# Eight instructions and one PSUM bank re-placed in an eight-core graph-convolution kernel

## The chip, the cores and the metric

One Trainium2 chip, all 8 cores. Each core runs the same program on its own 4 of the 32 samples; nothing passes between cores. The time is that of the slowest core, in device microseconds (us), as the median of several runs.

## The reference, cut to what matters

```python
h = relu(layernorm(x))                       # x: (32, 256, 1024), norm over the last axis
# the graph of _construct_adj: every column joined to the 8 "hub" columns (those with the
# 2nd to 9th largest column mean of h) and to itself; hubs are joined to all
g   = relu(aggregate(W1 @ h) + b1)           # W1 = adj, 256 x 256; g: (256, 1024) per sample
out = x + aggregate(W2 @ g) + b2             # W2 = adj as well
```

An ordinary column's aggregate is the mean over its own product and those of the 8 hubs; a hub's is the mean over all columns. So per sample the work is a normalisation, a first product with W, column sums that rank the hubs, a correction per row, a second product with W, and a correction of the 8 hub columns.

## The kernel before, in words

Samples are n = 0 to 3, their two blocks of 128 rows k (or m for the output side) = 0, 1. A tile (n, m) is 128 x 1024 floats. Every engine has an order written out by hand; semaphores join them. An engine executes its list in order, so that whatever waits holds up all that is listed behind it.

- **First stage.** DVE makes the mean and variance of the eight tiles (`bn_part`, L772; `bn_end`, `newton_a` to `shift`), two tiles interleaved; ACT makes the root (`std_dev`, L538) and the normalised tile (`h_tile`, L544). In the middle of that DVE list stands `bound_copy` (L767): it copies a scale from PSUM, which PE writes in `bound_all` (L1215). POOL's `scales` and PE's `sums` wait for the copy.
- **First product** (`gemm1`, L1176): samples 0 and 1 as float32, samples 2 and 3 as three float16 terms (high and low parts `h_split`). It fills three two-bank PSUM units (`ps_ring`) in turn; a unit is used again when `set_aside` (ACT L562, DVE L866) has copied the product to `g_f32`.
- **Column sums** (`colsum`, L1140) go to one bank `ps_cs`. When all eight tiles are in, DVE ranks the hubs (`rank`, L818 to L831), ACT copies the sums back (`colsum_back`, L532). `doubts` (L837 to L842) reads `ps_cs` again and sets flags for inputs with ties.
- **Correction.** `gather` copies the 8 hub columns of each product (sample 0 on ACT L631, samples 1 to 3 on POOL L326). `bias1` (DVE L853, L857) sums them to a bias, `g_tile` (ACT L577) makes g, `add_q` (sample 0, DVE L906) or `g_high` and `g_low` (samples 1 to 3: the high part on ACT L603 or DVE L913, the low part on DVE L920) make what the second product reads. `excess`, `hub_excess_of_mean` and `hub_value` make the hubs' own values, and `set_hubs` (POOL L457 and L468, ACT L587) writes them over the 8 hub columns; the last of these releases the sample's second product.
- **Second product** (`gemm2`, L1203): per tile two pieces of 512 columns, in the same three units; DVE's `output` (L931) scales each piece and adds x, and SP stores it.

PE's order is the table `PE_ORDER` (the last number of a `gemm1` or `gemm2` entry is its PSUM unit); ACT's, DVE's and POOL's are the lists of calls at L606, L935 and L478.

Of the kernel before, what the change touches and what calls it, by code (L numbers as in the profile page):

```python
# [7 lines left out]
def adjacency_gnn_kernel(nc, x, adj, b1, b2, out):  # L8
# [17 lines left out]
    ALU = mybir.AluOpType  # L26
# [5 lines left out]
    KT = S // P  # L32
# [20 lines left out]
    with ctx:  # L53
# [193 lines left out]
        def when_flagged(eng, body, flag=None):  # L247
# [3 lines left out]
            with eng.If_ne(flag, 0):  # L251
                for n in range(B):
# [7 lines left out]
                    ("gemm1_k1", 0, 0, 0), ("gemm1_k1", 0, 1, 1), ("colsum", 0, 1, KT),  # L260
                    ("gemm1_k0", 1, 0, 2), ("bound_all",), ("gemm1_k1", 1, 0, 2), ("colsum", 1),
                    ("gemm1_k0", 1, 1, 0), ("gemm1_k1", 1, 1, 0), ("colsum", 2), ("colsum", 3), ("sums",),
# [28 lines left out]
        SPARE = UNIT_OF["gemm2", B - 2, KT - 1]  # L291

        def place(n, m, cols):

            if cols.stop - cols.start < HALF and cols.stop == N:
                return ps_ring[SPARE][:, 0, 0:cols.stop - cols.start]
            start = cols.start % HALF
            return unit("gemm2", n, m)[:, cols.start // HALF, start:start + cols.stop - cols.start]
# [75 lines left out]
        def _(pool):  # L374
# [85 lines left out]
            def set_hubs(n, columns):  # L460
# [8 lines left out]
                ins.then_inc(s_hubset[n], 1)  # L469

            def add_bias2(n, m):
                pool.wait_ge(s_bias_t, 1)

                pool.wait_ge(s_h[n][m], 1)
                pool.tensor_scalar(x_sb[:, n, m], x_sb[:, n, m], 1.0, b2_t[:, m:m + 1], ALU.mult, ALU.add  # L475
                                   ).then_inc(s_xb[n][m], 1)
# [18 lines left out]
            hubs += [hub_registers(pool, 2)]  # L495
            set_hubs_f32(0, hubs[0])
            gather(pool, pool.tensor_copy, hubs[2], 2)
            hubs += [hub_registers(pool, 3)]
# [8 lines left out]
        def _(act):  # L507
# [14 lines left out]
            def weights_back():  # L522

                act.wait_ge(w_transposed, 1)
                nc.scalar.activation(w_t32[:, :, :].rearrange("p k s -> p (k s)"), ps_ring[2][:, 1], ACT.Copy
                                     ).then_inc(w_ready, 1)

            def colsum_back():
# [86 lines left out]
            std_dev(2, 0)  # L615
            h_tile(1, 1)
            set_aside(0, 0)
            std_dev(2, 1)
# [4 lines left out]
            h_tile(3, 0)  # L623
            h_tile(3, 1)
            h_high(3, 0)
            colsum_back()
            h_high(3, 1)
            set_aside(1, 0)
            q_values()
# [7 lines left out]
            g_tile(1, 1)  # L637
            g_high(1, 1)
            set_aside(3, 1)
            g_tile(2, 0)  # L640
            excess(1)
            g_tile(2, 1)
# [29 lines left out]
        def _(dve):  # L672
# [88 lines left out]
            def bound_inverse():  # L761
                cw.reach()
                V.reciprocal(bound_row[:, 3:4], bound_row[:, 2:3]).then_inc(s_bound_max, 1)

            def bound_copy():
                dve.wait_ge(s_bound_all, 1)
                V.tensor_copy(setup[:, LARGEST, :], ps_bound).then_inc(s_large, 1)  # L767

# [139 lines left out]

            def g_high(n, m):

                dve.wait_ge(s_q8, KT)
                dve.wait_ge(s_g[n][m], 1)
                V.tensor_scalar(g_split[:, n, 0, m], g_f32[:, n, m], q8[:, n, m:m + 1], None, ALU.add  # L913
                                ).then_inc(s_ghi[n][m], 1)

            def g_low(n, m):
# [37 lines left out]
            for tile, then in zip(TILES[2:], TILES[3:]):  # L954
                bn_part(*then, 0)
                inverse_std(*tile)
                if tile == TILES[3]:
                    bound_power()
                newton_a(*tile)
                if tile == TILES[4]:  # L960
                    bound_copy()
                bn_part(*then, 1)
                newton_b(*tile)
                if tile == TILES[3]:
                    bound_inverse()
                bn_end(*then)
                newton_c(*tile)
                shift(*tile)
                if tile == TILES[2]:
                    bound_largest()  # L970
            norm(*LAST)
            set_aside(0, 1)
            rank()
            set_aside(1, 1)
            bias1(0)
            excess(0)
            hub_excess_of_mean(0)
            set_aside(2, 1)
            add_q(0, 0)
            bias1(1)  # L980
            add_q(0, 1)
            hub_value(0)
            set_aside(3, 0)
            bias1(2)
            g_high(1, 0)
            g_low(1, 0)
            g_low(1, 1)
            hub_excess_of_mean(1)
            hub_value(1)
            doubts()  # L990
            output(0, 0, (0,))
            bias1(3)
            output(0, 0, (1,))
            g_low(2, 0)
            output(0, 1, (0,))
            g_low(2, 1)
# [112 lines left out]
        def _(pe):  # L1109
# [78 lines left out]
            def gemm2(n, m):  # L1188

                unit_free("gemm2", n, m)  # L1190

                if n in PRODUCT2_F32:
                    terms = [(w_t32[:, k], g_f32[:, n, k]) for k in range(KT)]
                else:
                    pe.wait_ge(w_ready, 1 + KT)
                    terms = [(w_t[:, w, k], g_split[:, n, l, k]) for k in range(KT) for w, l in TERMS]
                for cols in pieces(n, m):
                    if cols.stop - cols.start < HALF:

                        pe.wait_ge(s_o[n - 1][KT - 1], NH)  # L1200
# [119 lines left out]
```

## Time and profile before

| | |
|---|---|
| median of 3 runs (lowest, highest) | 73.74 us (73.44, 73.89) |
| the profiled execution: its own time | 73.91 us |
| its span on core 3, the slowest; the other cores | 72.0 us; 71.0 to 71.4 us |
| busy on that core | PE 62.2, DVE 55.1, ACT 46.4, POOL 31.9 us |
| first matmul of the first product | 10.3 us |
| PE between its last matmul of the first product and its first of the second | no wait, at 42.7 us |
| last matmul ends; last output piece on DVE ends | 67.0; 67.5 us |

The timeline gives each engine's instructions in order of time with start and length in us, an operation and its tiles; a bracket gives how long the engine stood idle before it, and what ended that. Matmul ends are modelled: eight records alone show a little longer than eight in a run.

### The profile page before, as it was taken

To read this page: it belongs to the slowest core of one execution; us is meant where nothing else is said; L and a number is where in the kernel's file an instruction comes from. 1 tells how busy PE (TensorE), PEld (TensorE's weight loads), DVE (VectorE), ACT (ScalarE), POOL (GpSimd) and SP (SyncE) were. 2 spreads that over 40 slices of the span, in tenths; PEclk is the share of its full clock that TensorE was granted. 3 is DMA by queue.
4 is the path that set the end of the run, shared out by engine and by line. 5 is a ranking of instruction groups with operands and counts; after the bars stand their busy time and mean duration, and the time that the engine had idled before them with its cause. 6 is when DMAs were issued, how large, how long until landed. Compare 5 with 4: busy or idle time off the path is not lost.

```text
span 72.0 us, 1200 instructions; the slowest of 8 cores (71.0 to 72.0 us)
## 1 busy us (share of the span) xinstructions
PE 62.2 (86%) x306; PEld 31.1 (43%) x306; DVE 55.1 (77%) x165; ACT 46.4 (64%) x90; POOL 31.9 (44%) x98
## 2 busy tenths in 40 slices
PE   1999949999999999799699999996999699999200
PEld 1899824444243443273344434441443344447000
DVE  4735698999919998489568986979999999976400
ACT  1600266748584679989899499999999999100000
POOL 5000003787607999997940062386403995000000
PEclk9999999999999999999999999999999999999997
DMA  0698999994000000000000000000060680899830
GB/s 0 187 206 252 341 337 321 323 309 200 5 9 0 0 0 0 0 0 0 0 9 0 0 0 0 0 0 0 9 273 18 246 330 11 323 394 357 295 101 9
DMA packets 3169, 8.76 MB, mean 122 GB/s; under 512 B 340, under 2 KB 856, under 8 KB 3160
## 3 DMA queue, kind: packets, MB, share of 16 engines
q1 hardware_dynamic: 3008, 8.52, 34.7%
q10 hardware_dynamic: 152, 0.13, 0.5%
q8 instruction: 4, 0.07, 0.4%
q14 instruction: 5, 0.04, 0.3%
HBM read 4.46 MB, written 4.19 MB: 120 GB/s over the span
## 4 chain that ended last, share of the span: by engine, by line
PE 31%; ACT 23%; DVE 20%; issue 9%; DMA 7%; POOL 1%; SPq 1%; ACTq 0%; DVEq 0%; POOLq 0%
PE ps_ring L1203 15%; PE ps_ring L1176 13%; DMA x_sb<-x 7%; ACT g_f L577 6%; ACT h_f L544 5%; DVE stats L772 5%; ACT g_f L562 3%; DVE h_f L931 3%; PE ps_cs L1140 3%; DVE g_split L920 2%; ACT gt L595 2%; ACT fv L532 2%; ACT g_split L603 2%; POOL g_split L468 1%; ACT h_split L550 1%
## 5 line engine op out<-in xcount | busy, mean ns | idle before, releaser
L1203 PE MATMUL ps_ring<-g_split,w_t 128*128 128x512 f16 (+1 forms) x78 | 15.9, 362 | 1.2 <-POOL g_split L468 1.2
L772 DVE BATCH_NORM_STATS2 stats<-x_sb 128x6 f32<-128x512 f32 x16 | 10.8, 681 | 2.0 <-DMA x_sb<-x 2.0
L931 DVE SCALAR_TENSOR_TENSOR h_f<-ps_ring,sc,x_sb 128x512 f32<-128x512 f32 (+1 forms) x17 | 11.4, 707 | 1.1 <-PE ps_ring L1203 1.0
L1203 PEld LDWEIGHTS ps_ring<-g_split,w_t 128*128 128x128 f16 x78 | 7.5, 97 | 9.7 <-issue 2.0
L544 ACT ACTIVATE h_f<-x_sb,nmr,rstd 128x1024 f32<-128x1024 f32 x8 | 9.9, 1240 | 2.1 <-DVE nmr L805 1.8
L1176 PE MATMUL ps_ring<-h_split,w_t 128*128 128x512 f16 x48 | 10.7, 379 | 0.6 <-ACT g_f L562 0.6
L435 POOL TENSOR_TENSOR h_split<-h_f,h_split 128x1024 f16<-128x1024 f32 x4 | 8.5, 2129 | 0.6 <-ACT h_split L550 0.4
L538 ACT ACTIVATE std<-meanvar,eps_t 128x1 f32<-128x1 f32 x8 | 2.4, 294 | 9.6 <-DVE meanvar L777 9.5
L1176 PE MATMUL ps_ring<-h_f,w_raw 128*128 128x512 f32 x16 | 7.4, 603 | 1.0 <-ACT h_f L544 1.0
L577 ACT ACTIVATE g_f<-g_f,bq,sc 128x1024 f32<-128x1024 f32 x6 | 7.4, 1230 | 1.1 <-DVE bq L857 1.1
L1176 PE MATMUL ps_ring<-h_f,w_t 128*128 128x512 f32 x16 | 7.7, 612 | 0.0
L920 DVE SCALAR_TENSOR_TENSOR g_split<-g_f,q,g_split 128x1024 f16<-128x1024 f32 x6 | 7.5, 1275 | 0.1
L1176 PEld LDWEIGHTS ps_ring<-h_split,w_t 128*128 128x128 f16 x48 | 4.6, 100 | 6.2 <-ACT g_f L562 1.1
L1203 PE MATMUL ps_ring<-g_f,w_t 128*128 128x512 f32 x16 | 7.1, 597 | 0.0
L603 ACT ACTIVATE g_split<-g_f,q 128x1024 f16<-128x1024 f32 x5 | 5.5, 1136 | 0.1
L326 POOL COPY hub_p<-g_f 128x2 f32 x24 | 4.3, 237 | 2.6 <-ACT g_f L562 2.6
L468 POOL COPY g_split<-u_split 128x4 f16 x24 | 3.1, 201 | 4.7 <-DVE g_split L920 3.7
L1247 PE MATMUL ps_ring<-ident 128*128 128x128 f32 x30 | 5.1, 340 | 0.1
L408 POOL TENSOR_SCALAR setup<-setup 128x1 f32<-128x1 f32 x2 | 0.5, 266 | 10.3 <-DVE setup L750 10.3
L475 POOL TENSOR_SCALAR x_sb<-x_sb,bias_t 128x1024 f32<-128x1024 f32 x4 | 4.5, 1119 | 1.3 <-ACT h_f L544 1.2
L1140 PE MATMUL ps_cs<-h_f,onehot 128*32 128x256 f32 x64 | 4.5, 387 | 0.5 <-ACT h_f L544 0.5
L1247 PEld LDWEIGHTS ps_ring<-ident 128*128 128x128 f32 x30 | 4.8, 250 | 0.3 <-DVE rows_used L713 0.3
(116 smaller groups left out, 88.5 us busy)
## 6 DMA issues: line engine op xcount, KB each, us to landing
x_sb<-x SPq DMA_DIRECT2D x7, 512.0 KB, 10.0
out<-h_f SPq DMA_DIRECT2D x6, 512.0 KB, 3.0
out<-h_f SPq DMA_DIRECT2D x3, 256.0 KB, 3.1
x_sb<-x SPq DMA_DIRECT2D x2, 256.0 KB, 4.4
adj_sb<-adj SPq DMA_DIRECT2D x1, 256.0 KB, 5.5
out<-h_f SPq DMA_DIRECT2D x1, 128.0 KB, 2.3
out<-h_f ACTq DMA_DIRECT2D x1, 128.0 KB, 3.1
bias_rows<-b ACTq DMA_DIRECT2D x2, 1.0 KB
```

Source lines behind the costliest of these rows:

```text
L435: pool.tensor_tensor(h_split[:, n, 1, k], h_f32[:, n, k], h_split[:, n, 0, k], ALU.subtract).then_inc(s_hlo[n][k], 1)
L475: pool.tensor_scalar(x_sb[:, n, m], x_sb[:, n, m], 1.0, b2_t[:, m:m + 1], ALU.mult, ALU.add).then_inc(s_xb[n][m], 1)
L544: nc.scalar.activation(h_f32[:, n, k], x_sb[:, n, k], ACT.Relu, bias=nmr[:, n, k:k + 1], scale=rstd[:, n, k:k + 1], accum_out=h_sum[:, k, ...
L577: nc.scalar.activation(g_f32[:, n, m], g_f32[:, n, m], ACT.Relu, bias=bq[:, n, m:m + 1], scale=product1_scale(n, m), accum_out=g_sum[:, n, ...
L603: nc.scalar.activation(g_split[:, n, 0, m], g_f32[:, n, m], ACT.Identity, bias=q8[:, n, m:m + 1]).then_inc(s_ghi[n][m], 1)
L772: c.mark(V.bn_stats(stats[:, n, k, hf], x_sb[:, n, k, hf * HALF:(hf + 1) * HALF]))
L920: V.scalar_tensor_tensor(g_split[:, n, 1, m], g_f32[:, n, m], q8[:, n, m:m + 1], g_split[:, n, 0, m], ALU.add, ALU.subtract).then_inc(s_gl ...
L931: V.scalar_tensor_tensor(result[:, n, m, cols], place(n, m, cols), sc2[:, m:m + 1], x_sb[:, n, m, cols], ALU.mult, ALU.add).then_inc(s_o[n ...
L1140: ins = MM(ps_cs[QUAD * q:QUAD * (q + 1), 0:QW], onehot[:, QUAD - n:2 * QUAD - n], h_f32[:, n, k, q * QW:(q + 1) * QW], start=(n == 0 and ...
L1176: ins = MM(unit("gemm1", n, m)[:, hf], w[:, m * P:(m + 1) * P], src[:, hf * HALF:(hf + 1) * HALF], start=k == 0 and z == 0, stop=k == KT - ...
L1203: ins = MM(place(n, m, cols), w[:, m * P:(m + 1) * P], src[:, cols], start=z == 0, stop=z == len(terms) - 1)
L1247: MM(ps_ring[2][:, 0, 0:P], ident[:, :], ident[:, :], start=True, stop=True)
```

## The change

Seven edits, none of which changes a value:

1. PE's `bound_all` stands one entry earlier, before sample 1's first `gemm1_k0`.
2. `bound_copy` moves from the middle of DVE's normalisation to ACT, behind `h_tile(1, 1)`.
3. ACT's `set_aside(1, 0)` moves ahead of `h_high(3, 0)`, `colsum_back` and `h_high(3, 1)`; `excess(1)` moves ahead of `set_aside(3, 1)` and `g_tile(2, 0)`.
4. DVE's `set_aside(2, 1)` moves behind `hub_value(0)`; `doubts` moves from behind `hub_value(1)` to behind `set_aside(1, 1)`.
5. The first 512 columns of the first second product, (0, 0), go to `ps_cs` in place of their unit. They wait for the sums' copy and the first flag; only the other 512 wait for `set_aside(2, 1)`.
6. `g_high(1, 0)` moves from DVE to POOL, between `set_hubs_f32(0)` and the gather of sample 2.
7. On DVE `hub_excess_of_mean(1)` and `hub_value(1)` move ahead of `g_low(1, 1)`, and the outputs of sample 0 are put behind it in one run.

```diff
-                    ("gemm1_k0", 1, 0, 2), ("bound_all",), ("gemm1_k1", 1, 0, 2), ("colsum", 1),
+                    ("bound_all",), ("gemm1_k0", 1, 0, 2), ("gemm1_k1", 1, 0, 2), ("colsum", 1),
...
+        def in_colsum_bank(n, m, cols):
+            return (n, m) == GEMM2_ORDER[0] and cols.start == 0
...
+            if in_colsum_bank(n, m, cols):
+                return ps_cs[:, cols]
...
             set_hubs_f32(0, hubs[0])
+            g_high(1, 0)
             gather(pool, pool.tensor_copy, hubs[2], 2)
...
+            def g_high(n, m):
+                pool.wait_ge(s_q8, KT)
+                pool.wait_ge(s_g[n][m], 1)
+                pool.tensor_scalar(g_split[:, n, 0, m], g_f32[:, n, m], 1.0, q8[:, n, m:m + 1], ALU.mult, ALU.add
+                                   ).then_inc(s_ghi[n][m], 1)
...
+            def bound_copy():
+                act.wait_ge(s_bound_all, 1)
+                nc.scalar.activation(setup[:, LARGEST, :], ps_bound, ACT.Copy).then_inc(s_large, 1)
...
             h_tile(1, 1)
+            bound_copy()
             set_aside(0, 0)
...
+            set_aside(1, 0)
             h_high(3, 0)
             colsum_back()
             h_high(3, 1)
-            set_aside(1, 0)
             q_values()
...
+            excess(1)
             set_aside(3, 1)
             g_tile(2, 0)
-            excess(1)
...
-                if tile == TILES[4]:
-                    bound_copy()
...
             set_aside(1, 1)
+            doubts()
             bias1(0)
             excess(0)
             hub_excess_of_mean(0)
-            set_aside(2, 1)
             add_q(0, 0)
             bias1(1)
             add_q(0, 1)
             hub_value(0)
+            set_aside(2, 1)
             set_aside(3, 0)
             bias1(2)
-            g_high(1, 0)
             g_low(1, 0)
-            g_low(1, 1)
             hub_excess_of_mean(1)
             hub_value(1)
-            doubts()
-            output(0, 0, (0,))
+            g_low(1, 1)
+            output(0, 0)
+            output(0, 1, (0,))
             bias1(3)
-            output(0, 0, (1,))
             g_low(2, 0)
-            output(0, 1, (0,))
             g_low(2, 1)
             output(0, 1, (1,))
...
                 for cols in pieces(n, m):
+                    if in_colsum_bank(n, m, cols):
+                        pe.wait_ge(s_csread, NQ)
+                        pe.wait_ge(s_flagrows, 1)
+                    else:
+                        unit_free("gemm2", n, m)
```

ACT at the end of the first stage, before: the last two normalised tiles (L544), the high parts of sample 3 (L550), the sums copied back (L532), the set-aside of (1, 0) (L562, from unit 2) and the q values (L570).

```order
L544 ACTIVATE h_f32,h_sum<-x_sb,nmr,rstd 128x1024 x2
L550 ACTIVATE h_split<-h_f32 128x1024
L532 ACTIVATE fv<-ps_cs 4x256 x4
L550 ACTIVATE h_split<-h_f32 128x1024
L562 ACTIVATE g_f32<-ps_ring2 128x1024
L570 ACTIVATE q8<-ps_mv,b1q,sc1 128x4 x2
```

The same place now (line numbers are those of the changed kernel: L562 the tile, L580 the set-aside, L568 the high part, L550 the sums, L588 the q values).

```order
L562 ACTIVATE h_f32,h_sum<-x_sb,nmr,rstd 128x1024 x2
L580 ACTIVATE g_f32<-ps_ring2 128x1024
L568 ACTIVATE h_split<-h_f32 128x1024
L550 ACTIVATE fv<-ps_cs 4x256 x4
L568 ACTIVATE h_split<-h_f32 128x1024
L588 ACTIVATE q8<-ps_mv,b1q,sc1 128x4 x2
```

The set-aside of unit 2 has moved ahead of four other steps, and nothing is left between the last high part and the q values.

DVE from sample 0's hub excess to its hub value, before: the difference (L883), the set-aside of (2, 1) (L866), the two q additions (L906) with sample 1's bias between them (L853, L857), the hub value (L890) and the set-aside of (3, 0).

```order
L883 TENSOR_TENSOR d_sum<-q,gt_sum 128x2 [waits hub_excess_ready0,q8_ready]
L866 COPY g_f<-ps_ring 128x1024 [waits gemm1_done]
L906 TENSOR_SCALAR g_f<-g_f,q 128x1024 [waits g_ready0_0,q8_ready]
L853 TENSOR_REDUCE hub_sum<-hub_p 128x2 [waits hub_products_gathered1,scales_ready]
L857 TENSOR_SCALAR bq<-hub_sum,sc,b1p 128x1 [waits hub_sum_ready]
L857 TENSOR_SCALAR bq<-hub_sum,sc,b1p 128x1
L906 TENSOR_SCALAR g_f<-g_f,q 128x1024 [waits g_ready0_1,q8_ready]
L890 TENSOR_SCALAR u<-g_sum,d_sum 128x1 [waits g_ready0_0,dve_hub_value_chain]
L890 TENSOR_SCALAR u<-g_sum,d_sum 128x1 [waits g_ready0_1]
L866 COPY g_f<-ps_ring 128x1024 [waits gemm1_done]
```

The same place now (L898 the difference, L921 the additions, L868 and L872 the bias, L905 the hub value, L881 the set-asides).

```order
L898 TENSOR_TENSOR d_sum<-q,gt_sum 128x2 [waits hub_excess_ready0,q8_ready]
L921 TENSOR_SCALAR g_f<-g_f,q 128x1024 [waits g_ready0_0,q8_ready]
L868 TENSOR_REDUCE hub_sum<-hub_p 128x2 [waits hub_products_gathered1,scales_ready]
L872 TENSOR_SCALAR bq<-hub_sum,sc,b1p 128x1 [waits hub_sum_ready]
L872 TENSOR_SCALAR bq<-hub_sum,sc,b1p 128x1
L921 TENSOR_SCALAR g_f<-g_f,q 128x1024 [waits g_ready0_1,q8_ready]
L905 TENSOR_SCALAR u<-g_sum,d_sum 128x1 [waits g_ready0_0,dve_hub_value_chain]
L905 TENSOR_SCALAR u<-g_sum,d_sum 128x1 [waits g_ready0_1]
L881 COPY g_f<-ps_ring 128x1024 [waits gemm1_done] x2
```

The two set-asides now stand together behind the hub value.

## Rows read from the trace of the kernel before

**Rows 1.** The page's slices of the span: granted TensorE clock in tenths.

```profile
PEclk9999999999999999999999999999999999999997
```

**Rows 2.** Timeline of PE: start, length, engine, line, operation, out<-in, [idle before<-releaser].

```profile
18.65 0.64 PE L1140 MATMUL ps_cs<-h_f,onehot 128*32 128x256 f32 x8
...
27.99 1.50 PE L1140 MATMUL ps_cs<-h_f,onehot 128*32 128x256 f32 x24
29.97 0.64 PE L1140 MATMUL ps_cs<-h_f,onehot 128*32 128x256 f32 x8 [0.48 <-ACT h_f L544]
...
31.45 2.75 PE L1176 MATMUL ps_ring<-h_split,w_t 128*128 128x512 f16 x12
34.77 7.94 PE L1176 MATMUL ps_ring<-h_split,w_t 128*128 128x512 f16 x36 [0.57 <-ACT g_f L562]
42.74 7.11 PE L1203 MATMUL ps_ring<-g_f,w_t 128*128 128x512 f32 x16
50.44 5.34 PE L1203 MATMUL ps_ring<-g_split,w_t 128*128 128x512 f16 x24 [0.59 <-POOL g_split L468]
...
56.47 10.54 PE L1203 MATMUL ps_ring<-g_split,w_t 128*128 128x512 f16 x54 [0.56 <-POOL g_split L468]
```

**Rows 3.** Timeline of DVE, first stage and ranking.

```profile
18.46 0.14 DVE L763 RECIPROCAL bound_row<-bound_row 1x1 f32<-1x1 f32 x1
...
21.55 0.16 DVE L767 COPY setup<-ps_mv 128x2 f32<-128x2 f32 x1 [1.52 <-PE ps_mv L1215]
...
32.90 1.22 DVE L831 FIND_INDEX8 rank_idx<-hubs,fv 4x8 uint32<-4x1032 f32 x1
```

**Rows 4.** Timeline of DVE, corrections of samples 0 and 1.

```profile
36.56 0.17 DVE L853 TENSOR_REDUCE hub_sum<-hub_p 128x2 f32<-128x16 f32 x1 [1.32 <-ACT hub_p L631]
...
38.41 1.22 DVE L866 COPY g_f<-ps_ring 128x1024 f32<-128x1024 f32 x1
39.54 0.74 DVE L906 TENSOR_SCALAR g_f<-g_f,q 128x1024 f32<-128x1024 f32 x1
...
45.18 2.48 DVE L920 SCALAR_TENSOR_TENSOR g_split<-g_f,q,g_split 128x1024 f16<-128x1024 f32 x2
...
48.90 0.42 DVE L837 TENSOR_REDUCE fv_min<-ps_cs 100x1 f32<-100x256 f32 x1
...
50.02 0.73 DVE L931 SCALAR_TENSOR_TENSOR h_f<-ps_ring,sc,x_sb 128x512 f32<-128x512 f32 x1
```

**Rows 5.** Timeline of ACT, four places.

```profile
20.32 1.00 ACT L562 ACTIVATE g_f<-ps_ring 128x1024 f32<-128x1024 f32 x1
...
33.69 1.02 ACT L562 ACTIVATE g_f<-ps_ring 128x1024 f32<-128x1024 f32 x1
...
35.27 0.60 ACT L631 ACTIVATE hub_p<-g_f 128x2 f32 x5
...
42.13 0.47 ACT L587 ACTIVATE g_f<-u 128x2 f32 x4
```

**Rows 6.** Timeline of POOL, hub columns and gathers of samples 2 and 3.

```profile
42.03 0.55 POOL L457 COPY g_f<-u 128x2 f32 x4 [5.17 <-DVE u L890]
42.58 1.06 POOL L326 COPY hub_p<-g_f 128x2 f32 x8
46.20 2.24 POOL L326 COPY hub_p<-g_f 128x2 f32 x8 [2.56 <-ACT g_f L562]
49.24 1.05 POOL L468 COPY g_split<-u_split 128x4 f16 x8 [0.80 <-DVE u_split L899]
```

**Rows 7.** Groups by line: operation and shapes xcount | busy us, mean ns | idle.

```profile
L475 POOL TENSOR_SCALAR x_sb<-x_sb,bias_t 128x1024 f32<-128x1024 f32 x4 | 4.5, 1119 | 1.3 <-ACT h_f L544 1.2
...
L570 ACT ACTIVATE q<-ps_mv,b1q,sc 128x4 f32<-128x4 f32 x2 | 0.6, 355 | 0.0
```

**Rows 8.** One line, 44 to 50 us: ns min/median/max of the gather of sample 3.

```profile
L326 POOL COPY hub_p<-g_f x8: 182/183/1256, 46.2 to 48.3; 128x2 f32 x8
```

**Rows 9.** A stretch: length, then busy us of PE, PEld, DVE, ACT, POOL, granted clock, DMA.

```profile
42.70:55.90 13.20, 12.58 (x43) 5.32 (x42) 11.63 (x29) 13.11 (x27) 5.87 (x35) 1.00 0.11 41
```

More of the change, by code:

```diff
@@ L763, in bound_inverse @@
                 V.reciprocal(bound_row[:, 3:4], bound_row[:, 2:3]).then_inc(s_bound_max, 1)
-            def bound_copy():
-                dve.wait_ge(s_bound_all, 1)
-                V.tensor_copy(setup[:, LARGEST, :], ps_bound).then_inc(s_large, 1)
             def bn_part(n, k, hf):
@@ L907, in add_q @@
                                 ).then_inc(s_gq[m], 1)
[L909 to L914, printed above, removed]
             def g_low(n, m):
@@ L1188, in gemm2 @@
             def gemm2(n, m):
-                unit_free("gemm2", n, m)
                 if n in PRODUCT2_F32:
```

## The prediction

> **What bounds the kernel now.** I read PE's timeline first, since the page gives PE the largest busy share. From 27.99 us to its end at 67.01 us PE works without a stop except at four places [rows 2]: 0.48 us before the last column sums, waiting for a normalised tile of ACT; 0.57 before the first product's sample 2 goes on, waiting for ACT's set-aside; 0.59 and 0.56 before samples 1 and 2 of the second product, waiting for POOL's hub columns. The reader is to see two things: PE sets the end, and all that can be won behind 28 us is those four stops, 2.2 us, as long as the matmuls themselves stay as long. Then I looked for what ends each stop. DVE's and ACT's timelines show why the tile is late: DVE stands 1.52 us before the bound copy [rows 3], in the middle of the normalisation, since PE's bound matmul is queued behind four matmuls. The set-aside of unit 2 ran on ACT at 33.69 to 34.71 [rows 5], while the product in it was complete before 24.4 (the next entry of PE's order had begun). For the hub columns I read DVE and POOL from 36 us on [rows 4, 6], and a stretch by engines: between 42.7 and 55.9 ACT is busy 13.11 of 13.20 us and DVE 11.63 [rows 9], so both run close behind PE, and a stop is cured only if both start earlier.
>
> **Part by part.** Times are those of the profiled execution, 73.91 us.
>
> *Bound matmul and copy (edits 1, 2).* PE comes to the moved matmul at 19.22, after the eight column sums of row 18.65 [rows 2]; its input was ready at 18.60 [rows 3], so PE does not wait, and the matmul only changes places with its neighbours. ACT reaches the copy at 20.3, where its set-aside begins now [rows 5]; the matmul is then long done. The copy from PSUM on ACT isn't in the trace: the nearest row, 128x4 with a scale and a bias, takes 0.355 us [rows 7]; nothing excludes a little less, and DVE's own took 0.16 [rows 3]. I take 0.3, between 0.16 and 0.36. DVE loses the wait of 1.52 and the copy, some 1.6 us, and is that much earlier from 20.0 on. ACT must keep up: behind the copy it has the set-aside (1.0) and four tiles with three roots, so the last tile, ready at 29.97 now, comes about 1.5 us earlier, at 28.4 to 28.5. PE reaches the matmuls that need it at 27.99 + 3 x 0.43 = 29.28 (eight column-sum records take 0.43 in a run: 1.50 less 0.64, over two [rows 2]), so 0.8 us are left. The column sums end at 27.99 + 0.64 + 3 x 0.43 = 29.92 in place of 29.97 + 0.64 = 30.61. **Term 1: 0.69 us**; at least the bare wait, 0.48.
>
> *Set-aside of (1, 0) (edit 3).* At 28.4 ACT makes it, done at 29.5; PE asks for it after the first twelve matmuls of sample 2, near 33.4. Those twelve at 7.94/36 = 0.2206 us take 2.65; the 36 behind them began 3.32 us after the first [rows 2]. **Term 2: 0.67 us**, at least 0.57. Queued behind it on ACT is the first high part of sample 3, begun at 29.5 where it is at 29.8 now, and the copying of the sums, which waits for DVE's first maximum until 30.4 anyhow. So the second product can begin at 42.74 - 0.69 - 0.67 = 41.38.
>
> *Is sample 0's hub write in time for 41.38 (edits 3, 4)?* It ends at 42.60 now, on ACT and on POOL [rows 5, 6], 0.14 us before PE comes; it must gain 1.1. The ranking ends at 34.12 [rows 3] and moves with term 1, to 33.43. ACT's gather, which starts at 35.27 [rows 5], no longer has the set-aside (1.02) ahead of it: it would start about 1.6 earlier, but the hubs' registers hold it to near 34.0. It ends near 35.2. DVE has the moved `doubts` in between: 50.02 - 48.90 = 1.12 us [rows 4]. Its set-aside of (1, 1) ends about 34.5, `doubts` at 35.6, so the bias starts at 35.6 against 36.56: 0.95 earlier, of which `doubts` takes 0.3. The two additions and the hub value gain more. The first addition starts at 39.54, because the set-aside of (2, 1) at 38.41 with its 1.22 us holds it [rows 4]; now it waits for ACT's g alone and starts near 37.65. That is 1.9 earlier, and sample 1's bias, the second addition and the hub value go with it. The hub write ends at about 40.7, 0.7 us before PE comes. What is late next is the set-aside itself: it runs from 39.8 to 41.0. PE's first piece doesn't need it, being in the column-sum bank, whose readers ended at 35.6; the second piece needs it at 41.38 + 7.11/4 = 43.2, and the set-aside of (3, 0), till 42.2, is needed by 44.9. So edit 5 costs nothing and only gives this cover 1.8 us more.
>
> *Sample 1 (edits 6, 7).* POOL's high part isn't in the trace. The nearest row is POOL's add of a bias to a 128x1024 tile, the same two operations, at 1.119 us [rows 7]; the far ends are DVE's 0.74 for an addition of that size [rows 4], and twice POOL's own, 2.2. I take 1.12: 40.55 to 41.7, behind POOL's share of the hub columns. The gather of sample 2 (1.06 [rows 6]) waits behind it and ends at 42.8; DVE, free at 42.2, stands 0.6 us for it, about what its own high part would have cost. Bias to 43.45, low part (2.48/2 = 1.24) to 44.7, hub value to 45.8 (ACT's excess, now ahead, is done at 43.9), second low part to 46.95. ACT runs 1.9 earlier all along, so its set-aside of (3, 1) ends near 44.9 and POOL's gather of sample 3 starts at 45.0. There lies the one tight place. One of those eight copies took 1256 ns where the median is 183 [rows 8], and the long one lies within DVE's low parts, 45.18 to 47.66 [rows 4, 6]. So the gather may end at 47.3, with 1.05 for the hub columns [rows 6] at 48.4, and PE wants them at 41.38 + 7.04 = 48.42. I take 0.1 of the 0.59 as left. **Term 3: 0.5 us**, between 0 and 0.59.
>
> The Trainium skill (GPSIMD Engine Reference, section Engine selection) puts elementwise work on VectorE, with GPSIMD about two times slower for two inputs and near line rate for one. A high part at twice DVE's 0.74, an estimate by the first half of that rule, would be 1.5 us and open this stop by 0.4 more: 71.8. The POOL row, one tensor in, sides with the second half.
>
> *Samples 2 and 3.* DVE after 46.95: three output pieces, the bias of sample 3, two low parts, to 52.0; hub columns to 53.1; PE wants them at 48.5 + 5.34 + 0.1 = 53.95. **Term 4: 0.56 us**, at least 0. For sample 3 ACT's high parts end at 55.4, DVE's low part at 56.9, the columns at 58; PE wants them at 59.2. The outputs stay behind PE, and each store is issued as far from the end as now; the tail behind the last matmul is unchanged.
>
> The sum: 0.69 + 0.67 + 0.5 + 0.56 = 2.42 us, so 73.91 - 2.42 = 71.49. The profiled run lies 0.17 above the median of the three; by that the median would be 71.3. I forecast 71.4.
>
> **The rivals.**
>
> *One hub stop stays.* POOL's chain (high part, gather, gather, columns) is late by one blocked copy, 1.26 us, or its high part takes 2.2. For it: rows 8, and that the margin at sample 1 is nil. Against: POOL's gather at 42.58 ran at full pace beside a DVE set-aside from PSUM [rows 6], and this is what DVE does during the high part. Term 3 is lost and up to 0.6 added: 71.9 to 72.6, say 72.0.
>
> *The front doesn't gain.* ACT is the engine that holds the normalised tiles (copy and set-aside ahead of them), or the hub write of sample 0 moves less than PE does, so that PE waits where it now comes just in time. What the moves promise is then not delivered, though each is made. The least that remains is the second stop, 0.57, with the hub write 0.5 to 1.2 earlier: 72.5 to 73.4, say 73.0. For it: two engines near full [rows 9], and many short steps of mine. Against: 0.7 and 0.8 us of margin.
>
> *Slower: POOL is kept off altogether.* Place: POOL's stretch from the hub write of sample 0 to the gather of sample 3. DVE's bias of sample 2, and all behind it, waits there in order. If the high part takes 2.2 (+1.1) and is itself stopped once (+1.26), and the gather of sample 2 takes 2.24 for 1.06 (+1.2), DVE is 3.5 us late and PE with it: 71.5 + 3.4 = 74.9. It opens the stop at once and makes the kernel slower from 2.5 us on. Against it: rows 6 again, and that no DVE row of low parts can stand before the high part is done.
>
> Another way to slower would be TensorE's clock with fewer pauses in its work. The granted clock is in the tenths' top class in every slice but the last, and 1.00 in the stretch of 13.2 us, with all eight cores at work [rows 1, 9]: the 2.4 GHz level. The Trainium skill (TensorE: Matmul & The Clock Gate, Part 1) tells of a limiter to 13/16 of the clock once three cores of a die run dense matmuls. By that rule PE's 33.1 us from 30.8 would cost 7.6 more, some 79 us; these rows do not show it in work just as dense between its stops.
>
> **How the numbers follow.** This kernel's measurement can tell about 1% (0.74 us) from no change. Chances: the forecast 0.60; one stop stays 0.20; the front doesn't gain 0.16; slower 0.04 (POOL 0.03, clock 0.01). Faster by over 1% is below 73.0: the first two and 0.06 of the third, 0.86. Within 1%: 0.10. Slower: 0.04. The range runs from all four terms at their largest under the fastest run (73.44 - 2.51 = 70.9) to terms 1 and 2 at their least and the others nil, from the median (73.74 - 0.48 - 0.57 = 72.7). It leaves out most of the third case and the slower ones, under 0.2.
>
> **What would show it.** In the changed kernel's timelines: DVE without a wait at 20 to 21.6 us; the 32 records of the last column sums of PE in one run, ended near 29.9; no PE stop before the 36 matmuls; the second product begun near 41.4 with the hub write done near 40.7; a stop of at most 0.2 before sample 1 and none before sample 2; the last matmul ending at about 64.6. I am wrong if PE stands for ACT or DVE at 41 us (second rival), if POOL's high part takes over 1.3 us or a gather is long in front of the bias of sample 2 (first and third), or if the end comes earlier without the time (the tail).

## The result and the profile after

The changed kernel takes **71.87 us** (median of 4 runs, 71.54 to 71.95); the kernel before took 73.81 beside it (4 runs, 73.44 to 73.95). The ratio is 0.9736, 95% interval 0.9688 to 0.9784. The forecast was 71.4 with a range of 70.9 to 72.7: it held, 0.47 us too low.

Where the time went is seen best if each core's span is cut at two events of PE: the first matmul of the first product and the end of the last matmul of the second. Means over the eight cores of the profiled executions, in us:

| | start, to the first product | PE's part | end, behind the last matmul | span |
|---|---|---|---|---|
| before | 9.79 | 56.68 | 4.87 | 71.34 |
| after | 9.46 | 54.28 | 5.43 | 69.17 |

PE's part is 2.40 shorter, the sum of the prediction to 0.02 us. In this pair of executions the end grew by 0.56 and the start gave 0.33. The start hangs on the loads; over the kernels here, in which nothing of it was changed, it lay anywhere from 9.39 to 9.89. The end varies too, and the pair overstates its growth. Of the runs that were not profiled only the cores' spans are known. Over all runs their mean fell from 71.38 (43 runs of the kernel before) to 69.06 (4 runs of the changed one), by 2.32, so that start and end together took 0.1 more if PE's part was the same in them. Besides, in these runs the slowest core lies further above the mean (0.71 for 0.57), and 0.2 us more lies outside the span (last section). 2.40 - 0.08 - 0.14 - 0.19 = 1.99, where the medians differ by 1.94.

One execution of all those here, of e9, shows a lower clock, 0.84 on the four cores of one die, and took 80.11 us; no ratio counts it.

Rows of before are those of core 3 [rows 2 to 6], so here is core 3 after; it starts the first product 0.86 us earlier, so lengths, not times of day, are compared. PE, from its timeline (start, length, engine, line, operation, out<-in, [idle before<-releaser]):

```profile
17.72 0.64 PE L1144 MATMUL ps_cs<-h_f,onehot 128*32 128x256 f32 x8
18.29 0.38 PE L1222 MATMUL ps_mv<-bound_row,ones 1*128 1x2 f32 x2
18.60 3.70 PE L1180 MATMUL ps_ring<-h_f,w_t 128*128 128x512 f32 x8
...
26.86 1.93 PE L1144 MATMUL ps_cs<-h_f,onehot 128*32 128x256 f32 x32
...
29.64 10.52 PE L1180 MATMUL ps_ring<-h_split,w_t 128*128 128x512 f16 x48
40.21 1.96 PE L1210 MATMUL ps_cs<-g_f,w_t 128*128 128x512 f32 x4
42.00 5.31 PE L1210 MATMUL ps_ring<-g_f,w_t 128*128 128x512 f32 x12
47.72 5.34 PE L1210 MATMUL ps_ring<-g_split,w_t 128*128 128x512 f16 x24 [0.41 <-POOL g_split L473]
...
53.12 10.55 PE L1210 MATMUL ps_ring<-g_split,w_t 128*128 128x512 f16 x54
```

Of the four stops of [rows 2] one is left, 0.41 us before sample 1 (0.59 before). The last column sums run as 32 in one, the 48 matmuls of samples 2 and 3 too, and sample 2 of the second product follows without a stop. What feeds these places, on ACT and then on POOL and DVE:

```profile
19.81 0.15 ACT L544 ACTIVATE setup<-ps_mv 128x2 f32<-128x2 f32 x1
...
27.62 1.00 ACT L580 ACTIVATE g_f<-ps_ring 128x1024 f32<-128x1024 f32 x1
...
33.57 0.60 ACT L650 ACTIVATE hub_p<-g_f 128x2 f32 x5 [0.97 <-issue]
...
39.60 0.47 ACT L605 ACTIVATE g_f<-u 128x2 f32 x4
```

```profile
40.03 1.12 POOL L480 TENSOR_SCALAR g_split<-g_f,q 128x1024 f16<-128x1024 f32 x1
41.10 1.04 POOL L331 COPY hub_p<-g_f 128x2 f32 x8
44.42 2.05 POOL L331 COPY hub_p<-g_f 128x2 f32 x8 [2.28 <-ACT g_f L580]
46.52 1.05 POOL L473 COPY g_split<-u_split 128x4 f16 x8
```

```profile
31.13 0.08 DVE L846 MATCH_VALUE_LOAD rank_idx<-hubs,fv 4x8 f32 x1 [0.19 <-ACT fv L550]
31.20 1.22 DVE L846 FIND_INDEX8 rank_idx<-hubs,fv 4x8 uint32<-4x1032 f32 x1
...
34.87 0.17 DVE L868 TENSOR_REDUCE hub_sum<-hub_p 128x2 f32<-128x16 f32 x1 [0.21 <-ACT hub_p L650]
...
42.24 0.17 DVE L868 TENSOR_REDUCE hub_sum<-hub_p 128x2 f32<-128x16 f32 x1 [0.76 <-POOL hub_p L331]
...
44.90 1.27 DVE L928 SCALAR_TENSOR_TENSOR g_split<-g_f,q,g_split 128x1024 f16<-128x1024 f32 x1
```

The bound copy is the 0.15 us at 19.81. The hub write of sample 0 ends at 40.07, and PE begins the second product 0.14 later. The gather of sample 3 takes 2.05, with one copy held until DVE's low part (44.90 to 46.17) is over, as in [rows 8]; POOL's hub columns (L473), for which PE stops, begin behind it. By the window from the second product to sample 2 (the columns of [rows 9]) ACT is again almost full, and the clock is the full one:

```profile
40.21:53.12 12.91, 12.50 (x43) 5.30 (x43) 11.95 (x23) 12.82 (x27) 8.42 (x40) 1.00 0.15 57
```

Now the end. From the lists of DMA issues and of SP's waits, core 3 before, with SP's last store from its timeline ahead (a store's columns: count, KB each, us from issue to landing, which is put to a store by the order of issue; a wait's: us, times, longest):

```profile
66.97 0.41 SPq L355 DMA_DIRECT2D out<-h_f  x1
...
out<-h_f SPq DMA_DIRECT2D x1, 128.0 KB, 2.3
out<-h_f ACTq DMA_DIRECT2D x1, 128.0 KB, 3.1
...
SPq L53 <- DMA out<-h_f: 2.5, 1, 2.5
SPq L53 <- PEq L53: 1.1, 1, 1.1
```

and core 3 after:

```profile
63.63 1.68 SPq L360 DMA_DIRECT2D out<-h_f  x1
...
out<-h_f SPq DMA_DIRECT2D x1, 128.0 KB, 3.2
out<-h_f ACTq DMA_DIRECT2D x1, 128.0 KB, 4.8
...
SPq L53 <- DMA out<-h_f: 3.1, 1, 3.1
SPq L53 <- PEq L53: 0.3, 1, 0.3
```

SP's last store instruction took 1.68 us where it took 0.41 to 0.44 on every core before, and the two last stores land 0.9 and 1.7 later after their issue. In the kernel before SP then stood 1.1 us more for the other engines to finish, after 0.3: some other engine ends later still, in both (see the table of the ends below). Core 6 after is the one whose SP was not held, and its stores landed nearly as before; yet its end is 5.21, 0.34 longer than the mean of before:

```profile
63.01 0.42 SPq L360 DMA_DIRECT2D out<-h_f  x1
...
out<-h_f SPq DMA_DIRECT2D x1, 128.0 KB, 2.4
out<-h_f ACTq DMA_DIRECT2D x1, 128.0 KB, 3.4
```

### The profile page after: what moved, and what is told of

Same layout as the page of the kernel before. It is cut to its first block, busy times and chain, and to the rows that moved or that the text cites. A ratio compares the mean times of both kernels' runs of the same rounds, so it can differ in the third digit from the quotient of the medians.

```text
span 69.9 us, 1206 instructions; the slowest of 8 cores (68.2 to 69.9 us)
## 1 busy us (share of the span) xinstructions
PE 61.7 (88%) x306; PEld 31.7 (45%) x306; DVE 54.5 (78%) x163; ACT 46.1 (66%) x91; POOL 33.3 (48%) x99
## 4 chain that ended last, share of the span: by engine, by line
PE 23%; DVE 23%; ACT 19%; DMA 11%; issue 9%; POOL 3%; SPq 2%; ACTq 1%; POOLq 0%; DVEq 0%
PE ps_ring L1210 23%; DVE stats L787 12%; DMA x_sb<-x 11%; ACT g_f L580 4%; ACT h_f L562 4%; ACT g_f L595 3%; ACT h_split L568 2%; ACT fv L550 2%; DVE nmr L820 2%; DVE nrm L805 2%; POOL g_split L473 1%; DVE meanvar L792 1%; POOL hub_p L331 1%; DVE rstd L815 1%; SPq L344 1%
## 5 line engine op out<-in xcount | busy, mean ns | idle before, releaser
L939 DVE SCALAR_TENSOR_TENSOR h_f<-ps_ring,sc,x_sb 128x512 f32<-128x512 f32 (+1 forms) x16 | 10.6, 706 | 0.9 <-PE ps_ring L1210 0.6
L562 ACT ACTIVATE h_f<-x_sb,nmr,rstd 128x1024 f32<-128x1024 f32 x8 | 9.9, 1238 | 2.0 <-DVE nmr L820 1.8
L1210 PE MATMUL ps_ring<-g_f,w_t 128*128 128x512 f32 x12 | 5.3, 592 | 0.0
L881 DVE COPY g_f<-ps_ring 128x1024 f32<-128x1024 f32 x4 | 4.8, 1208 | 0.0
L1180 PEld LDWEIGHTS ps_ring<-h_f,w_raw 128*128 128x128 f32 x16 | 2.9, 190 | 3.6 <-issue 3.6
```

What stands on the lines that cost most here:

```text
L562: nc.scalar.activation(h_f32[:, n, k], x_sb[:, n, k], ACT.Relu, bias=nmr[:, n, k:k + 1], scale=rstd[:, n, k:k + 1], accum_out=h_sum[:, k, ...
L881: V.tensor_copy(g_f32[:, n, m], unit("gemm1", n, m)[:, :, :].rearrange("p a n -> p (a n)")).then_inc(s_aside[n][m], 1)
L939: V.scalar_tensor_tensor(result[:, n, m, cols], place(n, m, cols), sc2[:, m:m + 1], x_sb[:, n, m, cols], ALU.mult, ALU.add).then_inc(s_o[n ...
L1180: ins = MM(unit("gemm1", n, m)[:, hf], w[:, m * P:(m + 1) * P], src[:, hf * HALF:(hf + 1) * HALF], start=k == 0 and z == 0, stop=k == KT - ...
L1210: ins = MM(place(n, m, cols), w[:, m * P:(m + 1) * P], src[:, cols], start=z == 0, stop=z == len(terms) - 1)
```

## Experiments

### The front: edits 1, 3 and 4 apart

**e1: the kernel before with edit 1 alone** (the copy stays on DVE).

```diff
-("gemm1_k0", 1, 0, 2), ("bound_all",), ("gemm1_k1", 1, 0, 2)
+("bound_all",), ("gemm1_k0", 1, 0, 2), ("gemm1_k1", 1, 0, 2)
```

> The kernel before with edit 1 alone: PE's bound matmul one entry earlier, the copy still on DVE. Theory: the wait of DVE (1.52 us) comes from the matmul's place in PE's queue; DVE reaches the copy at 20.0 and the matmul is over at 19.6, so the wait is gone without moving the copy, PE's last column sums run in one piece (0.69 us earlier), and PE saves 0.2 more since the eight matmuls of (1, 0) are no longer cut in two (4.71 us from the column sums before them to those behind in the kernel before, 4.51 in the changed one). All behind moves along: -0.7 to -0.9 us, ratio 0.988 to 0.990. Rival (the copy's place on DVE matters): DVE still waits, -0.2, ratio 0.997.

72.91 us, ratio 0.9882 (0.9845 to 0.992). From the first product to sample 2, 20.19 us in place of 21.15. PE on core 3:

```profile
25.91 1.93 PE L1140 MATMUL ps_cs<-h_f,onehot 128*32 128x256 f32 x32
...
32.01 7.94 PE L1176 MATMUL ps_ring<-h_split,w_t 128*128 128x512 f16 x36 [0.57 <-ACT g_f L562]
```

The column sums are in one run, the next stop unchanged. So one line in PE's table gives all of term 1 and 0.2 more; moving the copy to ACT adds nothing that can be seen.

**e2: the kernel before with ACT's `set_aside(1, 0)` moved alone** (the first half of edit 3).

```diff
+            set_aside(1, 0)
             h_high(3, 0)
             colsum_back()
             h_high(3, 1)
-            set_aside(1, 0)
```

> The kernel before with the set-aside of (1, 0) on ACT ahead of the high parts of sample 3, alone. In any case PE's stop of 0.57 us before the 36 matmuls goes. Theory: ACT's gather of sample 0 follows the ranking by 1.15 us in both kernels (34.12 to 35.27, 32.90 to 34.05), so the set-aside was not what held it, the hub write of sample 0 stays at 42.6 and PE, there at 42.07, waits for it some 0.5: gain at most 0.15 us, ratio 0.998 to 1.0. Rival (each stop counts by itself, as the prediction's term 2 has it): -0.67, ratio 0.991.

74.37 us, ratio 1.0078 (1.0041 to 1.0116): **slower** by 0.8%, a small loss but clear of the noise, which neither side expected. Core 3, from PE's, DVE's and ACT's timelines, in turn:

```profile
30.79 10.52 PE L1176 MATMUL ps_ring<-h_split,w_t 128*128 128x512 f16 x48
42.59 7.11 PE L1203 MATMUL ps_ring<-g_f,w_t 128*128 128x512 f32 x16 [1.28 <-ACT g_f L587]
```

```profile
32.67 0.08 DVE L831 MATCH_VALUE_LOAD rank_idx<-hubs,fv 4x8 f32 x1 [0.59 <-ACT fv L532]
```

```profile
29.16 1.00 ACT L562 ACTIVATE g_f<-ps_ring 128x1024 f32<-128x1024 f32 x1
30.06 1.05 ACT L550 ACTIVATE h_split<-h_f 128x1024 f16<-128x1024 f32 x1
31.01 1.56 ACT L532 ACTIVATE fv<-ps_cs 4x256 f32<-4x256 f32 x4
```

The stop of 0.57 is gone, and PE stands 1.28 before the second product. The set-aside, put ahead, makes the sums' copy (L532) later by its own length less what ACT stood there; the ranking waits 0.59 for it, the gather and the hub write with it. The move loses where the ranking's chain sets the second product, and pays only when that chain is shortened elsewhere.

**e3: the changed kernel with `set_aside(2, 1)` back ahead of the first addition** (undoes that part of edit 4).

```diff
             hub_excess_of_mean(0)
+            set_aside(2, 1)
             add_q(0, 0)
...
             hub_value(0)
-            set_aside(2, 1)
```

> The changed kernel with the set-aside of (2, 1) back ahead of the first q addition. Theory: hub write of sample 0 0.9 us later (41.4 in place of 40.5 on core 0), PE, which has 0.15 to spare, stands 0.75 before the second product, and POOL's high part, the gather of sample 2 and sample 1's hub columns follow, so that the stop of 0.41 stays: 0.8 to 1.0 us over the changed kernel, ratio 0.985 to 0.987. Rival (the stop before sample 1 takes it up): 0.3, ratio 0.978.

72.35 us, ratio 0.9836 (0.9778 to 0.9894); PE's part 0.82 longer, as expected; the time is 0.5 over the changed kernel's, less than the 0.8 to 1.0 expected. Core 3, PE and then DVE:

```profile
41.27 1.96 PE L1210 MATMUL ps_cs<-g_f,w_t 128*128 128x512 f32 x4 [0.90 <-ACT g_f L605]
```

```profile
36.93 1.22 DVE L881 COPY g_f<-ps_ring 128x1024 f32<-128x1024 f32 x1
38.07 0.75 DVE L921 TENSOR_SCALAR g_f<-g_f,q 128x1024 f32<-128x1024 f32 x1
```

The first addition is held by the set-aside again, and the gain of term 2 is lost. Edits 3 and 4 are one step.

### The middle: the stop that is left, edits 5 and 6

**e5: the changed kernel, POOL's hub columns of sample 1 ahead of the gather of sample 3.**

```diff
+            set_hubs(1, hubs[1])
             gather(pool, pool.tensor_copy, hubs[3], 3)
-            set_hubs(1, hubs[1])
```

> The changed kernel with POOL's writing of sample 1's hub columns put ahead of the gather of sample 3. The stop of 0.41 us before sample 1's second product follows that gather, one copy of which stood behind a low part of DVE (2.06 us for eight copies). Expected in any case: stop at most 0.15, PE's last matmul 0.3 us earlier against its first. Theory P: the time falls with it by 0.3 us, ratio 0.969. Theory S: the outputs of the last three tiles follow ACT's high parts of sample 3, which do not move, so the stores start where they did and the time does not change (0.973), the tail growing by 0.3.

71.91 us, ratio 0.9769 (0.9725 to 0.9813): no gain. The stop is 0.37 for 0.41. Core 3, DVE and then POOL:

```profile
45.50 1.28 DVE L928 SCALAR_TENSOR_TENSOR g_split<-g_f,q,g_split 128x1024 f16<-128x1024 f32 x1
```

```profile
47.14 1.05 POOL L473 COPY g_split<-u_split 128x4 f16 x8 [4.35 <-DVE g_split L928]
48.19 1.05 POOL L331 COPY hub_p<-g_f 128x2 f32 x8
```

The gather is out of the way, runs at full pace (1.05), and the columns wait for DVE's second low part instead (45.50 to 46.78). The stop has two causes, 0.04 us apart, and the expectation saw only the first.

**e9: the changed kernel with the high part of (1, 0) back on DVE** (undoes edit 6).

```diff
-            g_high(1, 0)                      # POOL's list
...
+            g_high(1, 0)                      # DVE's list
             g_low(1, 0)
```

> The changed kernel with the high part of tile (1,0) back on DVE (0.74 us) ahead of the low parts, in place of POOL (1.12 us). Theory: POOL's gather of sample 2 comes 1.1 us earlier, DVE stands 0.77 us for it now and so has the 0.74 us free; the stop before sample 1 stays within 0.2 of 0.41 us and the time within 0.15 us of the changed kernel's, so that this edit is worth nothing by itself. Rival: the low parts come 0.7 us later, sample 1's second product stands 0.7 us longer, 72.5 us.

71.65 us, ratio 0.9687 (0.9642 to 0.9732). Core 3, POOL, DVE and PE:

```profile
41.40 1.06 POOL L331 COPY hub_p<-g_f 128x2 f32 x8 [0.56 <-DVE g_f L880]
```

```profile
42.56 0.17 DVE L867 TENSOR_REDUCE hub_sum<-hub_p 128x2 f32<-128x16 f32 x1 [0.27 <-POOL hub_p L331]
42.76 0.46 DVE L871 TENSOR_SCALAR bq<-hub_sum,sc,b1p 128x1 f32<-128x1 f32 x2
43.14 0.74 DVE L927 TENSOR_SCALAR g_split<-g_f,q 128x1024 f16<-128x1024 f32 x1
```

```profile
48.89 5.34 PE L1217 MATMUL ps_ring<-g_split,w_t 128*128 128x512 f16 x24 [0.78 <-POOL g_split L473]
```

DVE's wait for the gather falls from 0.76 to 0.27, not to nothing as expected: the gather itself now waits for a set-aside. So the stop before sample 1 grows to 0.78, and PE's part by 0.29. Edit 6 does gain 0.3 on PE. Yet the time is no longer: over the runs the cores' mean span is 0.2 longer than the changed kernel's (69.24 for 69.06), and 0.2 us less lies outside the span (last section). The expected time came, by another way than the one expected.

**e10: the changed kernel without the column-sum bank** (undoes edit 5).

```diff
-            return (n, m) == GEMM2_ORDER[0] and cols.start == 0
+            return False
```

> The changed kernel without edit 5: the first piece of the second product in its own unit, waiting for the set-aside of (2, 1). Theory: that set-aside ends at 40.8 where PE comes at 40.69, PE stands some 0.15 there, and the stop of 0.41 before sample 1 is shorter by as much: no change, 0.973. Rival (the bank carries the gain, since the set-asides moved behind the hub value would otherwise hold PE): 0.5 us or more, 0.980.

71.82 us, ratio 0.9739 (0.9674 to 0.9804): no change. PE on core 3:

```profile
40.09 7.13 PE L1210 MATMUL ps_ring<-g_f,w_t 128*128 128x512 f32 x16 [0.26 <-DVE g_f L881]
47.39 5.34 PE L1210 MATMUL ps_ring<-g_split,w_t 128*128 128x512 f16 x24 [0.17 <-POOL g_split L473]
```

On half of the cores PE stands 0.26 to 0.31 for the set-aside, and the stop behind shrinks to 0.17: the wait only changes its place.

### The end: where the half microsecond went

**e4: the changed kernel with the output of tile (1, 1) ahead of sample 3's low parts on DVE.**

```diff
             output(1, 0)
+            output(1, 1)
             g_low(3, 0)
             g_low(3, 1)
-            output(1, 1)
```

> The changed kernel with DVE's two output pieces of tile (1, 1) put ahead of the two low parts of sample 3. In the changed kernel the tail from PE's last matmul to the end is longer than before (5.75 against 5.01 us on core 0, 5.9 against 5.0 on core 3), and SP's store instructions stand up to 1.7 us at issue. Theory S (the stores hold the end): the store of (1, 1) is issued some 3 us earlier (near 55 in place of 58.1), half a MB leaves the last six microseconds, the tail falls by 0.5 to 0.9 us with PE's end within 0.1 of where it is; ratio to the kernel before 0.961 to 0.967. Theory P (the end is PE's last matmul and a fixed tail): no change, 0.973. Sample 3's hub columns come 0.55 later, which PE has to spare (0.8).

71.38 us, ratio 0.9691 (0.9646 to 0.9737). PE's part as after (54.28), the end 4.76: an order of DVE's that PE never waits for shortens the end alone. That is the size that theory S expected of the end; e7 takes its reason away.

**e6: e4 and e5 together.**

> Both moves: output (1, 1) ahead of the low parts of sample 3, sample 1's hub columns ahead of the gather of sample 3. Theory S: the two add, since the stores are out of the way: 0.8 to 1.2 us under the changed kernel, ratio 0.957 to 0.963. Theory P: 0.3 us, 0.969.

72.06 us, ratio 0.9784 (0.973 to 0.9838); a new stop of 0.33 before sample 3 of the second product, since the later gather of sample 3 and the output ahead push its low parts back.

**e7: the changed kernel without the store of tile (1, 1).**

```diff
                     for z, cols in enumerate(stored):
+                        if (n, m) == (1, 1):
+                            continue
```

> The changed kernel without the store of tile (1, 1): SP leaves out that 512 KB transfer, all computation stays. Theory S: the tail behind PE's last matmul falls by 0.5 to 1.3 us, the transfer's share of the last six microseconds; ratio 0.957 to 0.967. Theory P: the transfer is over before the last ones start, no change, 0.973.

71.87 us, ratio 0.9767 (0.9721 to 0.9814): 512 KB less to store, and neither the time nor the hold of SP's last store (1.71 on average) changes. That this store's bytes made the end longer falls with this run.

What coincides with the hold is another transfer. The page lists a queue q8 that moves instructions; in the trace's records it moves 16 KB near the end, in 0.9 to 2.6 us. In ten kernels with the same ten stores on SP (80 cores) SP's last store follows the one ahead by 0.39 us; where it began 0.21 us or more ahead of that load (17 cores) it took 0.41 to 0.45, and where it began less than 0.1 ahead, or behind (50 cores), 0.88 to 2.47. Between, 10 were free and 3 held. A held store also ends with the load, 0.18 to 0.41 us behind its end in all 85 cores that show one. Theory C made of this: the load holds SP's store instruction, and that holds the end. Three kernels tested it; in each both last pieces go out on ACT's queue:

```diff
-                        if (n, m) == LAST and z == len(stored) - 1:      # SP skips the last piece
+                        if (n, m) == LAST and z >= len(stored) - 2:      # the last two
```

**e11: the changed kernel so. e12: the kernel before so. e13: e4 so.**

> The changed kernel, with the last two pieces of the last tile both stored from ACT's queue (before: the 512..768 piece on SP's, the 768..1024 piece on ACT's). Theory C, that SP's last store instruction is held because it begins while a 16 KB code load is under way (1.6 to 2.5 us on 7 cores of the changed kernel, 0.42 us on core 6, where the load began 0.12 us after it): SP's last issue is now the one 0.39 us earlier and takes 0.33 us; ACT's two take 0.4 to 0.5 us each, the last store lands at most 3.2 us after its issue; from the last matmul to the end 4.85 us (4.7 to 5.0) in place of 5.41, time 71.3 us (71.0 to 71.6). Rival D, that the stores land late because of the bytes that they share the DMA engines with, whatever queue issues them: 5.3 us or more, 71.7 to 72.0 us. Rival A, that the load holds whichever engine issues that piece: ACT's issue takes over 1.3 us, and the time is 71.9 us or more.

> The kernel before with the same edit (both last pieces from ACT's queue), as a control. Theory C: no issue of SP is held there (0.41 to 0.44 us on all 8 cores), so that there is nothing to gain: within 0.15 us of the kernel before. If ACT's queue is simply the quicker one for these bytes: 0.3 us or more faster here too.

> The changed kernel with the correction of tile (1,1) on DVE ahead of the low parts of sample 3 (e4_out11_early) and both last pieces on ACT's queue. Theory C: in e4 SP's last issue was still held, by 0.5 to 1.4 us, so that something is left: from the last matmul to the end 4.5 us (4.75 in e4), time 71.1 us (70.8 to 71.4). Rival D: as e4, 71.4 us.

71.65 us, ratio 0.9686 (0.9641 to 0.9732); 73.71, ratio 0.9984 (0.9955 to 1.0012); 71.32, ratio 0.9655 (0.9606 to 0.9704). ACT's second store on core 0, e11 and then e12:

```profile
64.36 1.04 ACTq L680 DMA_DIRECT2D out<-h_f  x1
```

```profile
66.68 1.47 ACTq L661 DMA_DIRECT2D out<-h_f  x1
```

The hold moved to ACT: in all 24 cores its second store takes 0.61 to 1.67 us and its first 0.38, though ACT's one store was free on every core of the other kernels, always at 0.38 and nearly always behind the load's start. So it isn't SP, nor the load alone: the second of two stores of one queue, 0.4 to 0.6 us apart, is held while that load is on. Theory C as expected for e11 (last landing at most 3.2 us after ACT's last issue, 71.3 us) missed, and so did its end for e13 (4.5; it is 4.76, as in e4). Of rival A the hold came, shorter than its 1.3 on 7 of 8 cores, and its time of 71.9 did not. e12 takes the time expected, though its second store is held where nothing was to be. The runs that bear on the end in one table, means over eight cores, us counted from the end of the last matmul (the last packet is that of the stores in the transfer's records; the landing of the lists above comes 0.4 to 0.6 behind it):

| | SP's last store takes | ACT's last | q8 load starts | last packet ends | q14 load ends | end |
|---|---|---|---|---|---|---|
| before | 0.42 | 0.38 | +0.29 | 3.23 | 3.36 | 4.87 |
| e1 | 0.42 | 0.38 | +0.32 | 3.28 | 3.68 | 5.14 |
| e12 | 0.33 | 1.45 | +0.34 | 3.83 | 3.41 | 4.87 |
| after | 1.71 | 0.38 | -0.08 | 4.36 | 3.88 | 5.43 |
| e7 | 1.71 | 0.38 | -0.14 | 4.12 | 3.77 | 5.22 |
| e9 | 1.74 | 0.38 | -0.13 | 3.73 | 3.26 | 4.81 |
| e11 | 0.33 | 1.10 | -0.07 | 4.03 | 3.62 | 5.08 |
| e4 | 1.38 | 0.38 | -0.88 | 3.44 | 3.20 | 4.76 |
| e13 | 0.33 | 1.00 | -0.89 | 3.64 | 3.26 | 4.76 |

Two things follow. The last packet ends at 3.2 to 3.3 where no store is held, and at 3.4 to 4.4 where one is. But the end does not follow it: in e12 it is 0.6 later than before and the end is the same, in e1 it is as before and the end 0.27 later. What the end does follow, in every row, is another load: 8 KB of instructions on queue q14, with the end 1.45 to 1.56 us behind it. On all 112 cores of the 14 profiled executions DVE's closing drain (its last step before the engines close together, L53) begins 1.11 to 1.50 us behind that load's end. On 101 of them it is the last drain of the core, on the other 11 SP's, which follows the landing; the end comes 0.22 to 0.28 behind the last drain. In the changed kernel 6 of 8 cores end by DVE. So the hold of a store is real, but that it made the end longer isn't shown. The q14 load takes 1.06 us in the changed kernel for 0.78 before and starts 0.24 later, while held stores are moving; whether they slow it was not tried.

Open stays what starts the first load, on q8: it began 0.8 us earlier with DVE's other list (e4, e6, e13). Whose code it is the records suggest: PE's branch over the code for flagged inputs (L251) ends 1.27 to 1.73 us behind the end of that load on all 112 cores. Why a load holds a second store was not tried either.

What of this holds beyond the profiled executions can be told from the spans alone. The cores' mean span over the runs (without the one of 80.11 us), less PE's part of the profiled execution, is 14.7 in before, e1, e2, e12 and e9, 14.8 to 14.9 in the changed kernel, e3, e5, e7, e10 and e11, and 14.4 to 14.6 in e4, e6 and e13.

e4 and e13 have the lowest medians, 0.5 us under the changed kernel; their intervals overlap its own, so they are likely, not shown, to beat it.

## Why the prediction was right, and where not

- **Bound matmul and copy.** Term 1 was 0.69. Between the anchors of [rows 2], the column sums at 18.65 and the first product's sample 2, before took 12.80 and after 11.92: 0.88. The column sums' part is 0.68; 0.20 more wasn't foreseen and lies ahead of them, where the eight matmuls that the bound matmul cut in two are one run now. ACT's copy took 0.15, below the bound of 0.16.
- **Set-aside of (1, 0).** Term 2 was 0.67; sample 2 to the second product went from 11.29 to 10.57, 0.72. e2 and e3 show what the term rested on: without edit 4 the same move makes the kernel slower.
- **Hub write of sample 0.** Forecast 0.7 us ahead of PE, measured 0.14. The step that failed is the gather's start, "the hubs' registers hold it to near 34.0", 0.57 behind the ranking. It came 1.15 behind it (32.42 to 33.57), the same as before the change, when a set-aside stood between: that was never what the gather waited for. So the bias starts 2.45 behind the ranking where 2.17 was forecast, half of the 0.56 that is missing. Another 0.16 is the ranking itself, which moved less than PE: it now stands 0.19 for ACT's copy of the sums (31.13), which the moved set-aside pushes back, as in e2. `doubts`, priced at 0.3, cost nothing, since DVE still stood 0.21 for the gather behind it.
- **Edit 5** at nothing: so (e10).
- **Sample 1.** Term 3 was 0.5; 7.70 became 7.51, **0.19**. POOL's high part took 1.12 as taken and the gather the one blocked copy; but all of DVE's and POOL's chain was half a microsecond later than the forecast, by the gather of sample 0, and there was no margin. Two small sums of this part are off, 45.8 + 1.24 (47.04, not 46.95) and PE's sixteen matmuls (7.11 in [rows 2], not 7.04); they don't change the term. The first rival, one hub stop that stays, came true by two thirds (0.41 of 0.59), without the further loss it allowed for.
- **The Trainium skill's engine rule** (GPSIMD Engine Reference, Engine selection), near line rate for one input and two times slower for two: the POOL row of 1.12 beside DVE's 0.74 is 1.5 times, halfway between, so this row does not side with one half as the prediction has it. The Trainium skill's limiter to 13/16 (TensorE: Matmul & The Clock Gate, Part 1) is not seen in the profiled execution: 1.00 in the window after, on all eight cores.
- **Samples 2 and 3.** Term 4 was 0.56; 6.03 became 5.40, 0.63, and the last stretch kept its length (10.54, 10.55). Edit 7 and the move of `excess(1)` were not run apart, so which move took this stop away isn't shown; edits 5 and 6 did not (e9 and e10 have no stop there), and edit 1 alone or the first half of edit 3 alone leaves it (0.57 in e1, 0.56 to 0.57 in e2).
- **The sum**, 2.42, is what PE of core 3 lost from the first anchor on (0.88 + 0.72 + 0.19 + 0.63), and that is in part luck: 0.31 too much in term 3, 0.31 too little in the rest.
- **The tail.** "The tail behind the last matmul is unchanged" failed. It grew by 0.56 in the profiled executions, with a q14 load that ends 0.52 later and DVE's closing drain behind it; over the runs start and end grew by some 0.1. The argument looked at when stores are issued, and not at how long the issue itself takes nor at what else moves at the end. So the forecast was 0.47 too low although PE's sum was right: 73.81 less PE's 2.40 is 71.41, and the rest is what the result's sum has beside PE, the start and end, the slowest core's distance and the time outside the span.

## What to carry to other kernels

A move that takes work ahead of another (e2) is priced with the chain that stands behind the moved-over instructions; here two edits, one a loss alone, gained only together. Before a stop is called cured, look for its second cause (e5: 0.04 us behind the first). And look for what really ends the program before its end is explained: here the last stores land later, but on 101 of 112 cores the end is another engine's closing drain behind a load of instructions.

## What was not expected of the hardware

- The second of two stores issued 0.4 to 0.6 us apart on one queue takes 0.6 to 2.5 us in place of 0.4 while 16 KB of instructions are loaded.
- DVE's closing drain begins 1.11 to 1.50 us behind the end of an 8 KB load of instructions on q14, on all 112 cores.
- Time outside the span, the run's time less the slowest core's span: 1.80 to 1.85 us on average in the kernels without POOL's high part (before, e1, e2, e9, e12) and 2.03 to 2.10 in the nine with it. The 0.2 us come with that instruction (e9 is the changed kernel with it on DVE) and stand in no row; the pair of profiled executions, 1.88 and 1.87, does not show them. Why was not tried.
- From the end of the ranking to the first use of its indices as registers ACT needs 1.15 us (1.16 on a few cores), in all 14 kernels, whatever stands between; 0.74 to 0.75 of it is the load of the registers (L323).
